# The copies of k out of PSUM, from ScalarE to the vector engine

**Profile.** One profiled execution on the slowest core, in us unless ns is written; L12 is line 12 of the kernel. 1 busy time (PEld: TensorE's weight loads), 2 busy tenths in 40 slices (PEclk: granted clock), 3 DMA queues, 4 the chain that ended last, 5 costly groups with the idle time before them and its releaser, 6 DMA issues.

```text
span 622.5 us, 7636 instructions
## 1 busy us (share of the span) xinstructions
PE 428.1 (69%) x2157; PEld 269.4 (43%) x2157; DVE 427.6 (69%) x1050; ACT 268.3 (43%) x600; POOL 321.8 (52%) x313
## 2 busy tenths in 40 slices
PE   2999999903878879688787878689897975030000
PEld 1556557702424435344344423558676864030000
DVE  8999993194645655666589894486878788960294
ACT  1977771015365775877836356522222210020122
POOL 2677777478777777730000000017777777837312
PEclk9999996555557896998957667655555555555555
DMA  7100000000000000010000000021000111031002
GB/s 259 53 1 1 0 0 3 13 1 1 1 2 1 3 3 1 3 34 0 1 1 0 2 0 2 1 18 9 8 9 8 9 8 9 6 117 33 7 0 50
DMA packets 20528, 10.53 MB, mean 17 GB/s; under 512 B 15875, under 2 KB 19295, under 8 KB 20241
## 3 DMA queue, kind: packets, MB, share of 16 engines
q1 hardware_dynamic: 10449, 8.11, 4.6%
q0 software_dynamic: 9712, 1.91, 3.7%
q10 hardware_dynamic: 336, 0.18, 0.1%
HBM read 6.15 MB, written 3.93 MB: 16 GB/s over the span
## 4 chain that ended last, share of the span: by engine, by line
PE 35%; DVE 24%; POOL 15%; issue 13%; ACT 8%; DMA 3%; POOLq 1%; SPq 0%; ACTq 0%; DVEq 0%
POOL last_edges L566 11%; PE ps L760 7%; PE ps L871 5%; PE ps L876 4%; POOL ends L624 4%; PE ps L865 3%; PE ps L740 3%; DVE negmax L1424 3%; PE ps L816 2%; PE ps L822 2%; DVE hot_lo L1521 2%; DVE adst_e L1512 2%; DVE big L1510 2%; PE ps L731 2%; PE ps L728 1%
## 5 line engine op out<-in xcount | busy, mean ns | idle before, releaser
L617 POOL DMA_INDIRECT state<-node_rows,src_idx x96 | 98.5, 1026 | 173.4 <-DMA node_rows<-tab 144.4
L606 POOL DMA_INDIRECT exchange<-lane_list,slot_i x104 | 105.4, 1013 | 32.2 <-issue 31.2
L1424 DVE TENSOR_REDUCE negmax<-ps 125x1 f32<-125x375 f32 x192 | 93.0, 541 | 33.8 <-PE ps L822 26.4
L566 POOL DMA_INDIRECT last_edges<-member x72 | 75.6, 1050 | 37.4 <-issue 21.6
L876 PEld LDWEIGHTS ps<-w2s,tok_x 128*125 128x125 f32 x192 | 47.4, 332 | 39.9 <-ACT tok_x L1054 22.7
L822 PE MATMUL ps<-big 64*125 64x375 bf16 x168 | 53.8, 418 | 13.7 <-DVE negmax L1424 13.5
L816 PE MATMUL ps<-big 64*125 64x375 bf16 x192 | 60.1, 407 | 2.5 <-DMA big<-maxT 0.8
L926 ACT ACTIVATE state<-ps 64x375 f32<-64x375 f32 x112 | 53.5, 477 | 15.0 <-PE ps L682 13.5
L876 PE MATMUL ps<-w2s,tok_x 128*125 128x64 f32 x192 | 43.7, 401 | 23.2 <-ACT tok_x L1054 22.5
L871 PE MATMUL ps<-add_in,w1s 65*128 (+1 forms) x64 | 49.2, 882 | 0.0
L760 PE MATMUL ps<-state,big 125*32 125x375 f32 x144 | 45.9, 610 | 4.3 <-ACT big L970 3.4
(11 more groups left out here) (301 smaller groups left out, 900.0 us busy)
## 6 DMA issues: line engine op xcount, KB each, us to landing
exchange<-lane_list,slot_i POOLq DMA_INDIRECT x104
state<-node_rows,src_idx POOLq DMA_INDIRECT x96, 2.4
last_edges<-member POOLq DMA_INDIRECT x72, 2.1
big<-in_gat_dst SPq DMA_DIRECT2D x1, 1024.0 KB, 7.2
big<-in_gat_src SPq DMA_DIRECT2D x1, 1024.0 KB, 9.6
big<-maxT SPq DMA_DIRECT2D x64, 1.5 KB
upper_rows<-big SPq DMA_DIRECT2D x1, 843.8 KB
edge_rows<-big SPq DMA_DIRECT2D x1, 843.8 KB
```

The source lines that it names most:

```text
L566: pool.indirect_dma_start(out=last_edges, out_offset=bass.IndirectOffsetOnAxis(ap=tgt_slot_i[:, c:c + 1], axis=0), in_=tgt_val[:, c:c + 1] ...
L606: pool.indirect_dma_start(out=exchange, out_offset=bass.IndirectOffsetOnAxis(ap=slot_i[:, c:c + 1], axis=0), in_=lane_list[:, c:c + 1], in ...
L617: pool.indirect_dma_start(out=got[:, c, :], out_offset=None, in_=node_rows, in_offset=bass.IndirectOffsetOnAxis(ap=src_idx[:, c:c + 1], ax ...
L1424: v.tensor_reduce(negmax[0:P, t:t + 1, head], ps[0:P, bank + t, 0:L], AX, ALU.max, negate=True).then_inc(max_done, 1)
```

**Old kernel.**

| | before |
|---|---|
| device time, median of 3 (lowest, highest) | 621.71 us (618.04, 621.81) |
| profiled execution, its own time / span of its trace | 624.28 / 622.5 us |
| PE busy | 428.1 us (69%) |
| vector engine (DVE) busy | 427.6 us (69%) |
| ScalarE (ACT) busy | 268.3 us (43%) |
| GpSimd (POOL) busy | 321.8 us (52%) |
| mean granted TensorE clock | 0.676 of full |

**Computes.**

```python
q = (x @ Wq + bq).reshape(B, N, H, hd)      # B = 8, N = 375, H = 8, hd = 8
k = (x @ Wk + bk).reshape(B, N, H, hd)
v = (x @ Wv + bv).reshape(B, N, H, hd)
scores = jnp.einsum('bihd,bjhd->bhij', q, k) / jnp.sqrt(jnp.asarray(hd, x.dtype))
col_bias = jnp.zeros((H, N), x.dtype).at[:, edge_tgt].set(eb.T)
scores = scores + col_bias[None, :, None, :]
attn = jax.nn.softmax(scores, axis=-1)
out = jnp.einsum('bhij,bjhd->bihd', attn, v).reshape(B, N, D)
return out @ Wo + bo
```

**Modification.** The branch for k0 to k3 leaves ScalarE's side of the shared banks and is put, as a plain copy with the same wait and the same semaphore, on the vector engine's side. There it stands in the same place of the common order. q stays on ScalarE. Each copy takes 128x375 f32 to bfloat16.

```diff
@@ -969,9 +969,6 @@
                     act.wait_ge(misc_full, 2 * half + (i + 1))
                     act.activation(qst[:, par, int(kind[1]), :], ps[:, bank, 0:L], ACT.Identity,
                                    bias=q_ones[:, 0:1]).then_inc(free, 1)
-                elif kind in ("k0", "k1", "k2", "k3"):
-                    act.wait_ge(misc_full, 2 * half + (i + 1))
-                    act.activation(kst[:, par, int(kind[1]), :], ps[:, bank, 0:L], ACT.Copy).then_inc(free, 1)
                 elif kind in ("max0", "max1"):
                     g = int(kind[3])
                     act.wait_ge(misc_full, 2 * half + (i + 1))
@@ -1401,6 +1398,9 @@
                 bank, free = 6 + i % 2, free_of(i)
                 if kind == "qk":
                     make_parts(b, freed(half, i))
+                elif kind in ("k0", "k1", "k2", "k3"):
+                    v.wait_ge(misc_full, 2 * half + (i + 1))
+                    v.tensor_copy(kst[:, par, int(kind[1]), :], ps[:, bank, 0:L]).then_inc(free, 1)
                 elif kind in ("norm0", "norm1"):
                     g = int(kind[4])
                     v.wait_ge(misc_full, 2 * half + (i + 1))
```

**Forecast.** A chain alternating between engines, each working in program order, was taken to bound a turn. Middle turns even, lead-in +1 us and turn 5 +1.4 us summed to +2.4 us, 624 us; predicted 623.5 us, range 616 to 630.

**Effect.** Run time went up by 1.4%.

The changed kernel took 629.83 us (median of 4 executions, 625.46 to 631.79), the kernel before beside it 620.79 us (618.04 to 621.81): a ratio of 1.0143, with a 95% interval of 1.0079 to 1.0207. Measured again later with 12 executions, the same kernel took 625.21 us (620.71 to 629.70) against 623.76 us (17 executions), with a ratio given as 1.0062 (1.0017 to 1.0108). This ratio leaves out, as slow, the six of the 17 executions of the kernel before that lie over 1.5% above its fastest one; the two medians, of all executions, differ by 1.45 us or 0.23%. So it is slower in both measurements, in the second by 0.2 to 0.6%, and the 9 us of the first are more than what comes back.

What follows compares the result with a forecast made beforehand.

Steps and rivals of the forecast that it cites:

- The copies' price: Vector engine: each moved k copy taken as 0.45 us, about 14.4 us for all 32.
- A middle turn comes out even: Middle attention turns: 0.3 us lost at q2 behind the reductions, about 0.25 us gained at q3 and the exponential.
- The lead-in at +1 us: Lead-in, eight copies: k1 to k3 stand behind 1.5 us reductions, against about 0.4 us saved on ScalarE; +1 us.
- Turn 5 at +1.4 us: Turn 5, vector engine nearly full: four copies cost 1.8 us, less 0.4 us for ScalarE's k copy on the chain.
- the case to which the prediction gave 0.20: Whole kernel: slower by over 1%, chance 0.20.
- the one at 0.68: Whole kernel: time within 1% of before, chance 0.68.
- The strongest way to the other side: ScalarE's relief counts at q copies and exponentials: 0.4 us twice in five turns, 3 us in the lead-in; 615 us.

**Why the prediction was right in direction and too small.**

**The cause of the outcome.** The profiled execution of the changed kernel is 5.5 us longer than that of before, and two places make it up. The first is turn 5 (measured from the addition of the attention's output in it to the next), the one turn in which the vector engine has both the copies of k and the lists of the graph layer: it took 33.46 us against 29.98 us, because the full vector engine makes three copies more in it and stands idle for 1.62 us before that of k2 until PE has made it. At the granted clock of the changed kernel's execution (0.61 over the first 10 us) the kernel before takes 30.38 us there, so about 3.0 us are the change's (33.27 us in its second profile) and 0.4 us the clock's. With turn 5's copies back on ScalarE the turn took 30.38 us and the kernel the time of before (ratio 1.0003, 0.9970 to 1.0037). The second is a wait in the tail, 6.25 us against 3.98 us; all that it is longer stands between a branch of the vector engine and its next operation (2.8 us against 0.6 us), where one packet of an instruction queue arrives.

**The copies' price** was forecast as 0.45 us, between a cast out of SBUF and a reduction out of PSUM. They take 0.549 us and hold the engine for 0.46 us. Right.

**"A middle turn comes out even."** Right, and by the forecast mechanism: 0.30 us are lost where q2 waits for the normalisation behind the reductions (forecast 0.3), 0.23 us are regained at q3 (forecast 0.25), and a turn takes 23.91 us against 23.90 us.

**The lead-in at +1 us.** Wrong in sign. The step that failed is that k1 to k3 "must now stand behind reductions" and lose by it. Between the vector engine's splitting of the first sequence's q and k and that of the third lie the eight copies; this stretch took 32.7 us in the four profiles with these copies on ScalarE and 32.1 us in the five with them on the vector engine, all at a granted clock of 0.50: 0.6 us gained. In seven of the eight places the vector engine stood idle until PE had made the k (for 0.15 to 1.84 us), so the copy stood behind no reduction there. Over the whole attention, too, the vector engine waited for PE (16.1 us in 21 of 32 cases), and PE seldom for it (2.4 us in 7 cases).

**Turn 5 at +1.4 us.** The mechanism, a full vector engine, was right and the size off: 3.48 us in the two first profiles, 2.9 to 3.1 us at equal clock. The term counted four copies as occupancy (1.8 us) less 0.4 us of relief. The copy of k0 cost nothing in the end: it delayed the vector engine by 0.45 us, and the interval in which it lies took 29.95 us in both kernels. Those of k1 and k3 cost what was forecast, 0.47 us and 0.46 us along the vector engine's work. The step that failed is k2: it costs its 0.46 us and the wait for PE, 2.17 us by the start of the next piece of the lists (0.10 us late before it, 2.27 us after it). The last 0.4 us fell in PE's work behind k3. A copy was counted as busy time, and not as a place in an in-order queue at which the queue can stop. With k2 alone back on ScalarE turn 5 took 30.91 us, 2.55 us less; with the lists ahead of the copies 30.92 us.

How much of this reaches the end goes with the granted clock. In these two kernels (k2 alone back, and the lists ahead of the copies) turn 6 took 26.66 us in place of 24.19 us, with a clock of 0.54 to 0.55 from 360 to 400 us against 0.67, and they took 0.7% and 0.6% more than before. With only turn 5's copies moved, and a clock of 0.78 in place of 0.61, turn 5 took 31.33 us, 1.35 us more than the kernel before at that clock: PE makes q2 and k2 in 0.8 us there and not in 1.4 us, and the idle time before the copy is 1.00 us. In four profiles with turn 5's k on ScalarE the stretch from turn 5 to the end of the attention took 68.9 to 69.2 us, in the five with k or most of it on the vector engine 69.5 to 72.7 us. Whether the lower clock in three of the five follows from the moved copies or is the execution's draw is not shown by one profile of each; the full change alone shows both, turn 6 in 24.19 us and in 23.48 us. The Trainium skill, "TensorE: Matmul & The Clock Gate", section "Part 1: The HAM clock gate (the "warmup" mystery)", says that this level is set by how busy TensorE has lately been, and that it varies from run to run; that it varies the traces show (0.78 and 0.61 in the same stretch of the same kernel), and no run here held it fixed.

**What the prediction did not have: the tail.** It reckoned with nothing behind the attention. The tail took 229.2 us against 226.8 us. The five profiles with the copies of the lead-in and of the looped turns on the vector engine (28 to 32 more instructions in its program ahead of a branch over long code) have an instruction packet in the last wait and 6.1 to 6.3 us in it, 2.8 to 3.0 us of them behind the branch; the three with at most 4 more have none and 3.9 to 4.0 us, 0.6 us behind the branch. Adding 39 one-element memsets to the kernel before, in idle time, brought the packet and 5.29 us, 1.6 us behind the branch. So instructions added ahead of the branch, whatever they do, bring the packet and 1.0 of the 2.2 us; the rest is not explained, and no run added just as many as the change does. The Trainium skill, "Runtime: NRT & Kernel Launch", section "Instruction fetch mechanics", says that a taken branch to a target outside the loaded window forces a fetch before execution goes on. The changed kernel's trace agrees: the branch is taken, the packet comes 1.0 us behind it, and the engine goes on 1.8 us after the packet. The kernel with the memsets fits less well: there the packet comes 0.2 us ahead of the branch, and again 1.8 us ahead of the engine's next operation.

**The measured 9 us.** Of the first measurement's 9.0 us (1.43%) the profile shows 5.5 us. A second measurement of the same kernel gave 0.62% (0.17% to 1.08%), about 4 us, and 1.45 us by the medians of all executions; the kernel before alone scatters from 615.4 to 626.2 us. At equal clock the parts add up to about 5 us: 0.4 us gained up to turn 5 (what was left of the lead-in's 0.6 us), about 3.0 us lost in turn 5 and 2.4 us in the tail. The rest is put down to the scatter of executions, whose longer ones have the lower clock; no run shows it apart. Of the forecast, +2.4 us within 616 to 630 us, the first measurement lies just inside the range and the second near its middle. That the second comes so near is in part luck: +1 us for the lead-in was 0.6 us the other way, turn 5 was counted at under half, and the tail at nothing. The first measurement fell under the case to which the prediction gave 0.20 (slower by over 1%), the second under the one at 0.68.

The strongest way to the other side, 3 us won in the lead-in and 4 us in the middle turns by ScalarE's relief, did not happen: ScalarE's busy time fell by 9.8 us, and turn 5 was reached 0.37 us sooner.

**What to carry to other kernels.**

A copy moved to another engine brings a wait into that engine's program order. Price it as its duration only where the engine would have been idle at that point anyway; where the engine is full and independent work stands behind the copy, add the time for which the producer is still busy. Look for such stretches by stage: here 29 of 32 copies cost the attention nothing and the three behind them about 3 us, over half of it as the wait in front of one. And after moving instructions, look once at waits far away from the change, in front of branches, for a packet of the instruction queue: the 28 copies outside turn 5, free where they stand, came with 2.3 us there.

**What the runs showed of the hardware.**

Code position has a price: 39 one-element memsets that run in idle time made a later wait 1.3 us longer, with an instruction packet in it (5.29 us against 3.98 us), and the time from a taken branch to the next operation went from 0.60 us to 1.57 us; with 28 to 32 instructions added elsewhere in the program it was 2.8 to 3.0 us. Removing a wait from the vector engine's path in turn 5 shortened that turn by 2.5 us, and the next one, at a granted clock of 0.54 to 0.55 in place of 0.67, was 2.5 us longer: a local gain can be gone one stage later. The same turn of the same kernel ran at 0.78 and at 0.61 of the full clock over its first 10 us in two executions, and took 0.4 us more at the lower one. Executions of one kernel differ by 10 us, and the longer ones have the lower mean clock (of the kernel before, 0.684 to 0.691 in the three fastest of 17, 0.674 to 0.679 in the three slowest).
